# Transposes of u into the bank of x and z, and the second half of z behind the convolution, in a vision block with a Mamba mixer and a mixture of experts

## Chip, cores and metric

One NeuronCore of a Trainium2 chip runs the whole block in one launch. The metric is the device time of that launch in microseconds (us), the median of several runs.

## What is computed

Sixteen images of 3 x 256 x 256 become grey and pass two Scharr filters; half the sum of the absolute edges is `h`, 256 tokens of 256 features an image. Then `h = h + mixer(layernorm(h))` and `h = h + experts(layernorm(h))`. The mixer, a state space model with 8 heads of 64, in short:

```
proj = u @ w_in.T
z, x, B, C, dd_dt, dd_A, trap, angles = split(proj)
A = min(-softplus(dd_A), -1e-4);  dt = softplus(dd_dt + dt_bias);  tr = sigmoid(trap)
theta = cumsum(tanh(angles) * dt * pi)
alpha = exp(A*dt);  beta = (1-tr)*dt*alpha;  gamma = tr*dt
base_t = B_t * (x_{t-1}*beta + x_t*gamma)
s_t = s_{t-1}*alpha + base_t          (32 of its 128 states rotated by theta)
y_t = sum(s_t * C_t) + D * x_t
out = (y * silu(z)) @ w_out.T
```

The experts are a shared one and the best two of eight, each `silu(t @ w1.T) @ w2.T`.

## The kernel before

The program has three blocks: a setup, the mixer with grey, convolution and both norms, and the experts. The change touches the mixer alone. It has no scheduler: every engine runs its own program, and semaphores order them. The recurrence is written as attention: for each head a 256 x 256 (lower triangular) matrix of scores times decays is made and multiplied with the inputs. Operands of products are split into a high and a low fp16 half, and `split3` (L321 to L323) does a product as three matmuls: high by high, high by low, low by high.

One table, ORDER, sets the order of work on all engines. In step s (`step`, L397) each engine goes through the table's names and runs those pieces that it has, each for its own image: stage A (grey, split, conv, ln1, u) for image s+2, stage B (the projections and gates) for s+1, stage C (the heads, the output product and its residual sum) for s, stage D (the second norm and the expert logits) for s-1. So a piece's place in the table is its place on each engine that has such a piece.

```
ORDER = ["k0", "turn", "dx", "h0", "ln2", "uT", "n2", "y0", "k1", "grey", "pa", "y1", "k2", "split", "pb",
         "px", "t3", "y2", "k3", "pc", "z0", "cg", "lg", "w", "y3", "xg", "xb", "th", "z1", "t1", "sin", "conv",
         "bt", "ln1", "xi", "u", "t2"]
```

The pieces and lines that matter here:

- `turn` (L872 to L880): TensorE transposes u, the normalized image, with 4 matmuls (L878) into a bank; `uT` copies it out, high half on ScalarE (L496), low half on VectorE (L699).
- `k0` to `k3`: two heads each. TensorE broadcasts the cumulative log decays (L989) and makes the scores (L997, L999); ScalarE makes decays (L567, L568), GpSimd masks them (L634), VectorE adds the unrotated scores (L797) and multiplies with the decays (L803). `y0` to `y3` (L970 to L972) multiply with the inputs.
- `pa`, `px`, `z0`, `z1`: projections of u. `pa` gives the gate logits (128x56 matmuls), then the columns of B and C that are rotated, copied out on ScalarE (L509), then the plain ones. VectorE adds the bias (L711), ScalarE takes absolute value, exponential and logarithm (L512, L514, L516), and VectorE goes on at L716. `z0` and `z1` are the halves of z, each 6 matmuls of 512 columns into bank R2, read by ScalarE as a silu (L543).
- `y1` and `y3` of VectorE end the gating of half the heads each (L814, L816). `th` makes the angles (L957 to L960), which VectorE reduces (L772, L775) and ScalarE turns into sines (L548). `t1` transposes the gated output (L1021), `conv` is the two filters for image s+2 (24 split matmuls and 4 with L867), and `t2` the product with w_out, whose residual sum on VectorE is L828.
- `ln1` sums the absolute edges (L689), takes moments and lets GpSimd make 1/sqrt (L594, L596); `u` is the normalization (L669).

Banks: R3 holds the transposed u, then the gate logits and the unrotated scores, and at the end of a step the output of `t2`. R2 holds x's first half, z's first, z's second.

Of the kernel before, what the change touches and what calls it, by code (L numbers as in the profile page):

```python
# [24 lines left out]
ACT = mybir.ActivationFunctionType  # L25
ALU = mybir.AluOpType
AX = mybir.AxisListType

P = 128
NIMG, W = 16, 256  # L30
# [6 lines left out]
KC, HC = W // P, HID // P  # L37
# [12 lines left out]
S_U, S_W = 64.0, 256.0  # L50
# [34 lines left out]
def build(nc, x, consts, taps, edge_taps, w_in, w_out, bias_row, d_row, w_gate, w_ffn, slot_init, out):  # L85
    root = ExitStack()
    with root:
# [27 lines left out]
        m["s_lo"] = root.enter_context(nc.semaphore("mixer_weights_lo"))  # L115
        setup_block(nc, m, x, consts, taps, edge_taps, w_in, w_out, bias_row, d_row, w_gate)
        mixer_block(nc, m, x, w_ffn)
        expert_block(nc, m, consts, w_ffn, out)

# [198 lines left out]
def split3(pe, out, a, b, start, stop):  # L318


    pe.matmul(out, a[0], b[0], start=start, stop=False, skip_group_check=True)  # L321
    pe.matmul(out, a[0], b[1], start=False, stop=False, skip_group_check=True)  # L322
    return pe.matmul(out, a[1], b[0], start=False, stop=stop, skip_group_check=True)  # L323


def mixer_block(nc, m, x, w_ffn):
    with ExitStack() as ctx:
# [3 lines left out]
        R0, R1, R2, R3, CB, GA, GB, YB = bank  # L331
# [9 lines left out]
        s_ut, s_uh, s_ul = sem("uT_psum"), sem("uT_hi"), sem("uT_lo")  # L341
# [3 lines left out]
        s_sz = sem("silu_z")  # L345
# [6 lines left out]
        s_cumc = sem("cum_sbuf")  # L352
        s_th, s_rnd, s_fr, s_sin, s_bt, s_ct = (sem(n) for n in (
            "theta_psum", "theta_round", "theta_frac", "sincos", "B_rotated", "C_rotated"))
        s_gp, s_g0s, s_full = sem("g0_and_sums_psum"), sem("g0_sbuf"), sem("scores_full")
# [6 lines left out]
        s_h, s_h0 = sem("h_done"), sem("residual_kept")  # L362
# [11 lines left out]
        def wait(eng, s, v):  # L374

            if not isinstance(v, int) or v > 0:
                eng.wait_ge(s, v)
# [7 lines left out]


        ORDER = ["k0", "turn", "dx", "h0", "ln2", "uT", "n2", "y0", "k1", "grey", "pa", "y1", "k2", "split", "pb",
                 "px", "t3", "y2", "k3", "pc", "z0", "cg", "lg", "w", "y3", "xg", "xb", "th", "z1", "t1", "sin", "conv",
                 "bt", "ln1", "xi", "u", "t2"]
        STAGE = {n: "A" for n in ("grey", "split", "conv", "ln1", "u")}  # L390
        STAGE.update({n: "C" for n in ("k0", "k1", "k2", "k3", "y0", "y1", "y2", "y3", "w", "t1", "t2", "dx")})
# [76 lines left out]
        def _(act):  # L468
            A = nc.scalar.activation
# [23 lines left out]
            def uT(b, p):  # L493
                act.wait_ge(s_ut, b + 1)
                wait(act, s_pz, 2 * b)
                A(m["uT"][0], R3[:, :].rearrange("p (k t) -> p k t", k=KC), ACT.Copy, scale=S_U).then_inc(s_uh, 1)  # L496

            def w(b, p):

# [39 lines left out]
            def z(mt):  # L539
                def piece(b, p):  # L540
                    act.wait_ge(s_pz, 2 * b + mt + 1)
                    wait(act, s_og, 2 * (b - 1))
                    A(m["sz"][p][:, mt], R2[:, :], ACT.Silu, scale=inv).then_inc(s_sz, 1)  # L543
                return piece
# [33 lines left out]
            def t3(b, p):  # L578
                act.wait_ge(s_nt, b + 1)
                wait(act, s_lg, b)  # L580
                A(m["xnT"], R1[:, :].rearrange("p (k t) -> p k t", k=KC), ACT.Copy).then_inc(s_ntc, 1)

            program(act, dict(grey=grey, split=split, conv=conv, h0=h0, uT=uT, w=w, pa=pa, pb=pb, pc=pc, px=px, cg=cg, z0=z(0),
                              z1=z(1), sin=sin, t1=t1, t3=t3,
                              **{f"k{j}": pair(j) for j in range(4)}))
# [65 lines left out]
        def _(dve):  # L651
            v = nc.vector
            STT, TS, TT = v.scalar_tensor_tensor, v.tensor_scalar, v.tensor_tensor
# [42 lines left out]

            def uT(b, p):
                nw(s_uh, b)
                STT(m["uT"][1], R3[:, :].rearrange("p (k t) -> p k t", k=KC), S_U, m["uT"][0], ALU.mult,  # L699
                    ALU.subtract).then_inc(s_ul, 1)  # L700

            def w(b, p):
# [87 lines left out]
            def pair(j):  # L790
                def k(b, p):
                    for i in range(2):
                        n = NH * b + 2 * j + i
                        dve.wait_ge(s_sc, n + 1)
                        if i == j == 0:
                            nw(s_g0s, b)
                        TT(G[i][:, 0:384], G[i][:, 0:384], m["g0"][p], ALU.add).then_inc(s_full, 1)  # L797
                    for i in range(2):
                        n = NH * b + 2 * j + i
                        dve.wait_ge(s_mask, n + 1)  # L800
                        dve.wait_ge(s_full, n + 1)
                        wait(dve, s_y, n - 1)
                        TT(m["mt"][i], G[i][:, 0:384], m["dec"][i], ALU.mult).then_inc(s_mt, 1)  # L803
                return k

            def half(b, p, hh):

                cols = slice(hh * W, (hh + 1) * W)
                dve.wait_ge(s_y, NH * b + 4 * hh + 4)
                if hh == 0:  # L810
                    wait(dve, s_ot, 2 * b)
                    dve.wait_ge(s_dx, 2 * b + 2)
                y = YB[:, :].rearrange("p (m n) -> p m n", m=2)
                TT(m["og"][:, :, cols], y, m["xs"][p][:, :, cols], ALU.add).then_inc(s_yd, 1)  # L814
                dve.wait_ge(s_yd, 2 * b + hh + 1)
                TT(m["og"][:, :, cols], m["og"][:, :, cols], m["sz"][p][:, :, cols], ALU.mult).then_inc(s_og, 1)  # L816
# [28 lines left out]
            for lo, w32, hi in m["low_parts"]:  # L845
                STT(lo, w32, S_W, hi, ALU.mult, ALU.subtract).then_inc(s_lo, 1)
            program(dve, dict(grey=grey, split=split, ln1=ln1, u=u, uT=uT, w=w, pa=pa, pb=pb, pc=pc, cg=cg, th=th, bt=bt, xi=xi, t1=t1, t2=t2, ln2=ln2, n2=n2, lg=lg, y1=lambda b, p: half(b, p, 0),
                              y3=lambda b, p: half(b, p, 1), **{f"k{j}": pair(j) for j in range(4)}))

        @block.tensor  # L850
        def _(pe):
            mm = nc.tensor.matmul
            wi, wo, uT = m["wi"], m["wo"], m["uT"]
# [16 lines left out]

            def turn(b, p):
                pe.wait_ge(s_u, 2 * b + 2)  # L872
                wait(pe, s_h, b - 1)
                wait(pe, s_cumc, b)
                wait(pe, s_g0s, b)
                for k in range(KC):
                    for mt in range(2):
                        last = nc.tensor.transpose(R3[:, k * W + mt * P:k * W + (mt + 1) * P],  # L878
                                                   m["u"][:, mt, k * P:(k + 1) * P], m["ident"])
                last.then_inc(s_ut, 1)  # L880

            def proj_t(o, c, n):
                for k in range(KC):
                    last = split3(nc.tensor, o, [w[:, k, c:c + n] for w in wi], [u[:, k, :] for u in uT], k == 0, k == KC - 1)
                return last

            def proj(o, mt, c, n):
                for k in range(KC):
                    last = split3(nc.tensor, o, [u[:, k, mt * P:(mt + 1) * P] for u in uT],
                                  [w[:, k, c:c + n] for w in wi], k == 0, k == KC - 1)  # L890
                return last

            def pa(b, p):
                if isinstance(b, int) and b == 0:
                    pe.wait_ge(s_lo, 4)
                pe.wait_ge(s_uh, b + 1)
                pe.wait_ge(s_ul, b + 1)
                proj(R3[:, 384:384 + NM], 0, C_M, NM)
                proj(R3[:, 384 + NM:384 + 2 * NM], 1, C_M, NM).then_inc(s_pm, 1)
                wait(pe, s_fr, b)  # L900
                proj_t(R0[:, 0:W], C_BR, P)
                proj_t(R0[:, W:2 * W], C_CR, P).then_inc(s_pr, 1)
                proj_t(R1[0:96, 0:W], C_BN, 96)
                proj_t(R1[0:96, W:2 * W], C_CN, 96).then_inc(s_pn, 1)
# [143 lines left out]
            def lg(b, p):  # L1048
                pe.wait_ge(s_ntc, b + 1)
                for mt in range(2):  # L1050
                    for k in range(KC):
                        last = mm(R1[:, mt * NE:(mt + 1) * NE], m["xnT"][:, k, mt * P:(mt + 1) * P], m["wg"][:, k, :],
                                  start=k == 0, stop=k == KC - 1, skip_group_check=True)
                last.then_inc(s_lg, 1)

            program(pe, dict(conv=conv, turn=turn, pa=pa, px=px, cg=cg, th=th, z0=z(0), z1=z(1), t1=t1, t2=t2, t3=t3, lg=lg,
                             **{f"k{j}": pair(j) for j in range(4)}, **{f"y{j}": pair_y(j) for j in range(4)}))

# [578 lines left out]
```

## Time and profile before

| | |
|---|---|
| median of 3 runs | 1299.04 us (1298.2 to 1299.7) |
| profiled execution, its own time | 1298.11 us |
| its span | 1296.1 us |
| TensorE busy (PE) | 1170.7 us, 90% |
| VectorE busy (DVE) | 797.0 us, 61% |
| ScalarE busy (ACT) | 697.0 us, 54% |
| GpSimd busy (POOL) | 492.2 us, 38% |
| mean granted clock of TensorE | 0.935 |

PE is TensorE's matmuls, PEclk the clock that it was granted as a share of 2.4 GHz. Idle time "<-" something was ended by that. Starts are in us from the start of the span.

### The profile page before, as it was taken

The numbers are of one execution on the slowest core, as the hardware profiler recorded it, in microseconds if no ns is written. First come the engines' busy times: TensorE is split into PE (matmuls) and PEld (weight loads), VectorE is DVE, ScalarE is ACT, GpSimd is POOL, SyncE is SP. The second block draws the span as 40 slices with busy tenths as digits, with TensorE's granted clock in tenths as the row PEclk, the third lists the DMA queues.
The fourth block names the chain that finished last, engine by engine and source line by source line (L and its number), as shares of the span: only waits on it lengthen the run. The fifth ranks groups of instructions, "written<-read, shape, count | busy, mean of one in ns | idle before, by whom it ended". The sixth has DMA issues, their size and how long they took to land. (4 is left out here: it accounts for less than half of the span.)

```text
span 1296.1 us, 29057 instructions
## 1 busy us (share of the span) xinstructions
PE 1170.7 (90%) x9822; PEld 1005.7 (78%) x9823; DVE 797.0 (61%) x1515; ACT 697.0 (54%) x1288; POOL 492.2 (38%) x531
## 2 busy tenths in 40 slices
PE   2698888898888899888768999999999999999998
PEld 1477777787777777777657899899999999999997
DVE  6578888887888888877837764333333333333332
ACT  2566655666655666655515775444444444444443
POOL 0323434323433333333300775144444444444421
PEclk9888888998888998888958999999999999999999
DMA  5111122221022222011212653123333333332325
GB/s 169 41 58 40 36 74 74 75 73 53 23 70 73 73 73 73 14 60 50 65 45 71 211 190 122 50 41 49 49 49 49 49 49 49 49 49 49 57 42 163
DMA packets 61987, 88.97 MB, mean 69 GB/s; under 512 B 8882, under 2 KB 52578, under 8 KB 61874
## 3 DMA queue, kind: packets, MB, share of 16 engines
q1 hardware_dynamic: 44290, 65.64, 15.8%
q0 software_dynamic: 17072, 20.61, 10.0%
q10 hardware_dynamic: 576, 2.09, 0.5%
q8 instruction: 29, 0.48, 0.1%
q14 instruction: 20, 0.16, 0.0%
HBM read 56.41 MB, written 26.88 MB: 64 GB/s over the span
## 5 line engine op out<-in xcount | busy, mean ns | idle before, releaser
L323 PE MATMUL bank<-scratch,ffn_lo 128*128 128x256 f16 x1008 | 277.6, 275 | 0.0
L1370 ACT ACTIVATE scratch<-bank 128x512 f32<-128x512 f32 x220 | 130.8, 595 | 260.2 <-PE bank L323 245.4
L1416 DVE SCALAR_TENSOR_TENSOR scratch<-scratch 128x512 f16<-128x512 f32 x220 | 152.4, 696 | 171.0 <-ACT scratch L1375 171.0
L321 PE MATMUL bank<-scratch,ffn_hi 128*128 128x256 f16 x880 | 241.3, 274 | 7.0 <-DVE scratch L1409 7.0
L321 PE MATMUL bank<-ffn_hi,scratch 128*128 (+1 forms) x880 | 239.9, 273 | 1.8 <-DVE scratch L1424 1.8
L322 PE MATMUL bank<-scratch,ffn_hi 128*128 128x256 f16 x880 | 241.3, 274 | 0.0
L323 PE MATMUL bank<-ffn_hi,scratch 128*128 (+1 forms) x880 | 239.9, 273 | 0.0
L322 PE MATMUL bank<-ffn_lo,scratch 128*128 (+1 forms) x880 | 239.9, 273 | 0.0
L1337 POOL DMA_INDIRECT h_sum<-scratch x78 | 125.7, 1611 | 206.8 <-DVE scratch L1431 194.9
L321 PE MATMUL bank<-scratch 128*128 128x256 f16 (+3 forms) x512 | 153.6, 311 | 27.1 <-PEq L178 24.1
L322 PE MATMUL bank<-scratch 128*128 128x256 f16 (+3 forms) x512 | 154.1, 309 | 0.0
L323 PE MATMUL bank<-scratch 128*128 128x256 f16 (+3 forms) x512 | 153.0, 307 | 0.0
L1375 ACT ACTIVATE scratch<-scratch 128x512 f16<-128x512 f32 x220 | 138.5, 629 | 8.9
L634 POOL TENSOR_SCALAR_AFFINE_SELECT ffn_lo<-ffn_lo 128x256 f32<-128x256 f32 x128 | 52.9, 415 | 184.9 <-ACT ffn_lo L568 184.3
L1431 DVE TENSOR_SCALAR scratch<-bank,scratch 128x256 f32<-128x256 f32 x78 | 34.1, 479 | 128.2 <-PE bank L323 128.2
L323 PEld LDWEIGHTS bank<-scratch,ffn_lo 128*128 (+1 forms) x1008 | 99.6, 99 | 12.6
L321 PEld LDWEIGHTS bank<-scratch,ffn_hi 128*128 (+1 forms) x880 | 86.6, 98 | 18.5 <-DVE scratch L1409 4.3
L567 ACT ACTIVATE ffn_lo<-bank,ffn_lo 128x256 f32<-128x256 f32 x128 | 60.8, 475 | 73.4 <-PE bank L989 73.1
L1330 POOL DMA_INDIRECT scratch<-x_rows,scratch x78 | 79.1, 1014 | 54.6 <-issue 22.5
L321 PEld LDWEIGHTS bank<-ffn_hi,scratch 128*128 128x128 f16 x880 | 86.1, 98 | 11.7 <-issue 2.3
L321 PEld LDWEIGHTS bank<-scratch 128*128 128x128 f16 (+1 forms) x512 | 56.1, 110 | 50.0 <-issue 28.9
L322 PEld LDWEIGHTS bank<-scratch,ffn_hi 128*128 (+1 forms) x880 | 86.6, 98 | 10.4
(216 smaller groups left out, 2575.3 us busy)
## 6 DMA issues: line engine op xcount, KB each, us to landing
scratch<-in_x SPq DMA_DIRECT2D x16, 768.0 KB, 5.9
scratch<-in_w_ffn SPq DMA_DIRECT2D x16, 640.0 KB
ffn_lo<-in_w_ffn SPq DMA_DIRECT2D x16, 512.0 KB, 5.0
h_sum<-ffn_lo SPq DMA_DIRECT2D x16, 256.0 KB, 4.2
x_rows<-ffn_lo SPq DMA_DIRECT2D x16, 256.0 KB, 4.4
scratch<-x_rows SPq DMA_DIRECT2D x16, 256.0 KB
scratch<-h_sum SPq DMA_DIRECT2D x16, 256.0 KB, 2.9
ffn_hi<-scratch SPq DMA_DIRECT2D x8, 448.0 KB, 6.3
```

The costliest lines, as they stand in the source:

```text
L321: pe.matmul(out, a[0], b[0], start=start, stop=False, skip_group_check=True)
L322: pe.matmul(out, a[0], b[1], start=False, stop=False, skip_group_check=True)
L323: return pe.matmul(out, a[1], b[0], start=False, stop=stop, skip_group_check=True)
L567: A(m["dec"][i][:, 0:W], cb, ACT.Exp, scale=-1.0, bias=m["cumc"][p][:, 0, hd:hd + 1])
L634: g.affine_select(out=v, in_=v, compare_op=ALU.is_ge, fill=0.0, base=0, pattern=[[0, 2], [1, P]], channel_multiplier=-1).then_inc(s_mask, 1)
L1330: pool.indirect_dma_start(xt[i % 2][:, h, :], None, m["xd"], col(ids, 2 * (i - S1) + h)).then_inc(s_xg[i % 2], 16)
L1337: pool.indirect_dma_start(m["h_dram"], col(ids, 2 * (i - S1) + h), ysb[i % 2][:, h, :], None, compute_op=ALU.add).then_inc(s_add, 16)
L1370: A(hs[n % 2], H[n][:, :], ACT.Silu, scale=inv1).then_inc(s_silu, 1)
L1375: A(hT[r][0][:, 2 * n:2 * n + 2, :], hs[n % 2].rearrange("p (c t) -> p c t", c=2), ACT.Copy, scale=S_FH).then_inc(s_hh, 1)
L1416: STT(hT[r][1][:, c, :], hs[n % 2].rearrange("p (c t) -> p c t", c=2), S_FH, hT[r][0][:, c, :], ALU.mult, ALU.subtract).then_inc(s_hl, 1)
L1431: last = v_.tensor_scalar(ysb[r][:, h, :], Y[:, h * W:(h + 1) * W], gate[:, bass.ds(2 * i - (2 * S1 - h), 1)], None, ALU.mult)
```

## The change

Three edits. `turn` writes bank R2 in place of R3 (and both halves of `uT` read it there); with that it waits for the silus of z of the images before (`s_sz`), which read R2 last, and no longer for the residual sum (`s_h`), the cumulative decays and the unrotated scores of R3. The wait for the residual sum goes ahead of the first matmul of `pa`, which is now the first to write R3. And `z1` moves in the table from ahead of `t1` to behind `conv`.

```
@@ ORDER
-                 "px", "t3", "y2", "k3", "pc", "z0", "cg", "lg", "w", "y3", "xg", "xb", "th", "z1", "t1", "sin", "conv",
+                 "px", "t3", "y2", "k3", "pc", "z0", "cg", "lg", "w", "y3", "xg", "xb", "th", "t1", "sin", "conv", "z1",
                  "bt", "ln1", "xi", "u", "t2"]
@@ scalar, uT
-                A(m["uT"][0], R3[:, :].rearrange("p (k t) -> p k t", k=KC), ACT.Copy, scale=S_U).then_inc(s_uh, 1)
+                A(m["uT"][0], R2[:, :].rearrange("p (k t) -> p k t", k=KC), ACT.Copy, scale=S_U).then_inc(s_uh, 1)
@@ vector, uT
-                STT(m["uT"][1], R3[:, :].rearrange("p (k t) -> p k t", k=KC), S_U, m["uT"][0], ALU.mult,
+                STT(m["uT"][1], R2[:, :].rearrange("p (k t) -> p k t", k=KC), S_U, m["uT"][0], ALU.mult,
@@ tensor, turn
                 pe.wait_ge(s_u, 2 * b + 2)
-                wait(pe, s_h, b - 1)
-                wait(pe, s_cumc, b)
-                wait(pe, s_g0s, b)
+                wait(pe, s_sz, 2 * b)
                 for k in range(KC):
                     for mt in range(2):
-                        last = nc.tensor.transpose(R3[:, k * W + mt * P:k * W + (mt + 1) * P],
+                        last = nc.tensor.transpose(R2[:, k * W + mt * P:k * W + (mt + 1) * P],
                                                    m["u"][:, mt, k * P:(k + 1) * P], m["ident"])
@@ tensor, pa
                 pe.wait_ge(s_uh, b + 1)
                 pe.wait_ge(s_ul, b + 1)
+                wait(pe, s_h, b - 1)
                 proj(R3[:, 384:384 + NM], 0, C_M, NM)
```

On TensorE, at the end of a step, before: the last matmuls of `th`, then `z1` (512 columns), `t1` (L1021) and the first matmul of `conv`.

```order
L960 MATMUL bank<-scratch,ffn_hi 128x128
L321 MATMUL bank<-scratch 128x512
L322 MATMUL bank<-scratch 128x512
L323 MATMUL bank<-scratch 128x512
L321 MATMUL bank<-scratch 128x512
L322 MATMUL bank<-scratch 128x512
L323 MATMUL bank<-scratch 128x512
L1021 MATMUL bank<-scratch,ffn_lo 128x128 x8
L321 MATMUL bank<-scratch 128x256
```

The same place after the change (lines below the table's edits are one or two lower in number):

```order
L958 MATMUL bank<-scratch,ffn_hi 128x256
L959 MATMUL bank<-scratch,ffn_hi 128x128
L1020 MATMUL bank<-scratch,ffn_lo 128x128 x8
L321 MATMUL bank<-scratch 128x256
L322 MATMUL bank<-scratch 128x256
```

`t1` now follows `th` at once, and the six 512-column matmuls stand between the last of `conv` and the first of `t2`.

On ScalarE at the end of the same step, before: the mixer's slice of expert weights (L501), the silu of `z1` (L543), the copies of `t1` (L575), the sine (L548), the absolute values of `conv` (L485, L486) and the table load for the exponentials of `k0`.

```order
L501 ACTIVATE ffn_hi<-ffn_lo 128x1024
L543 ACTIVATE ffn_hi<-bank 128x512
L575 ACTIVATE ffn_lo<-bank 128x512 x2
L548 ACTIVATE ffn_hi<-ffn_hi 128x1024
L485 ACTIVATE scratch<-bank 128x256
L486 ACTIVATE bank<-bank 128x256
L485 ACTIVATE scratch<-bank 128x256
L486 ACTIVATE bank<-bank 128x256
L567 ACT_TABLE_LOAD
```

After the change:

```order
L501 ACTIVATE ffn_hi<-ffn_lo 128x1024
L575 ACTIVATE ffn_lo<-bank 128x512 x2
L548 ACTIVATE ffn_hi<-ffn_hi 128x1024
L485 ACTIVATE scratch<-bank 128x256
L486 ACTIVATE bank<-bank 128x256
L485 ACTIVATE scratch<-bank 128x256
L486 ACTIVATE bank<-bank 128x256
L543 ACTIVATE ffn_hi<-bank 128x512
L567 ACT_TABLE_LOAD
```

The sine (L548) and the silu come in the other order, and no table load is added between them. VectorE, GpSimd and the DMA queues keep their order.

## Rows read from the trace of the kernel before

**Rows 1.** Busy time by stretch: PE, PEld, DVE, ACT, POOL, then PEclk, DMA.

```profile
56.90:638.00 581.10, 515.94 (x4025) 424.59 (x4023) 480.88 (x953) 351.72 (x720) 206.23 (x285) 0.89 0.19 58
...
680.00:1296.10 616.10, 604.20 (x5498) 541.56 (x5498) 266.84 (x440) 315.77 (x515) 274.87 (x223) 0.99 0.34 76
```

**Rows 2.** PE's waits up to 600 us: us in total, times, longest.

```profile
PE bank L878 <- DVE scratch L669: 48.7, 15, 4.7
```

**Rows 3.** PE in order of time in one step: start, us, engine, line.

```profile
406.71 0.50 PE L999 MATMUL bank<-ffn_lo,ffn_hi 64*128 64x128 f32 x4
410.72 1.08 PE L878 MATMUL bank<-scratch 128*128 128x128 f32 x4 [3.51 <-DVE scratch L669]
412.07 0.69 PE L970 MATMUL bank<-ffn_hi,ffn_lo 128*128 128x64 f32 x2 [0.27 <-DVE ffn_lo L803]
...
415.85 0.86 PE L999 MATMUL bank<-ffn_lo,ffn_hi 64*128 64x128 f32 x4
```

**Rows 4.** DVE in order of time in the same step.

```profile
409.14 0.88 DVE L669 TENSOR_SCALAR scratch<-scratch 128x256 f32<-128x256 f32 x2 [1.00 <-POOL scratch L596]
409.95 0.68 DVE L828 SCALAR_TENSOR_TENSOR ffn_lo<-bank,scratch 128x512 f32<-128x512 f32 x1
...
411.48 1.00 DVE L803 TENSOR_TENSOR ffn_lo<-bank,ffn_lo 128x384 f32<-128x384 f32 x2
...
414.83 0.73 DVE L669 TENSOR_SCALAR ffn_lo<-ffn_lo,scratch 128x256 f32<-128x256 f32 x2 [0.74 <-POOL scratch L596]
416.75 1.03 DVE L797 TENSOR_TENSOR bank<-bank,scratch 128x384 f32<-128x384 f32 x2 [1.18 <-PE bank L999]
...
422.37 0.19 DVE L716 SCALAR_TENSOR_TENSOR scratch<-scratch 128x32 f32<-128x32 f32 x1 [2.17 <-ACT scratch L516]
```

**Rows 5.** DVE's waits from 60 to 600 us: us in total, times, longest.

```profile
DVE scratch L716 <- ACT scratch L516: 31.3, 14, 2.4
DVE bank L797 <- PE bank L999: 19.3, 15, 3.7
```

**Rows 6.** Stretches at the lower clock: start:end, length, PE busy, PEclk, DMA, GB/s.

```profile
335.64:342.47 6.83, 6.83 (x45) 0.50 0.00 0
...
178.63:188.87 10.24, 8.99 (x52) 0.50 0.00 0
...
410.74:417.56 6.82, 6.55 (x40) 0.50 0.00 0
...
605.30:612.10 6.80, 6.80 (x45) 0.50 0.01 2
```

**Rows 7.** PE in order of time: the start of turn in five steps.

```profile
179.62 1.09 PE L878 MATMUL bank<-scratch 128*128 128x128 f32 x4 [3.52 <-DVE scratch L669]
...
218.15 0.63 PE L878 MATMUL bank<-scratch 128*128 128x128 f32 x4 [2.90 <-DVE scratch L669]
...
333.98 0.63 PE L878 MATMUL bank<-scratch 128*128 128x128 f32 x4 [2.94 <-DVE scratch L669]
...
372.03 0.63 PE L878 MATMUL bank<-scratch 128*128 128x128 f32 x4 [2.93 <-DVE scratch L669]
...
603.18 0.63 PE L878 MATMUL bank<-scratch 128*128 128x128 f32 x4 [2.34 <-DVE scratch L669]
```

**Rows 8.** PE, then DVE, in order of time around z1 and t1.

```profile
396.88 0.38 PE L321 MATMUL bank<-scratch 128*128 128x512 f16 x1
...
398.18 1.04 PE L1021 MATMUL bank<-scratch,ffn_lo 128*128 128x128 f32 x8
...
397.12 0.69 DVE L816 TENSOR_TENSOR ffn_lo<-ffn_lo,ffn_hi 128x512 f32<-128x512 f32 x1
```

**Rows 9.** POOL in order of time: k0's masks in the step of rows 3.

```profile
408.99 0.89 POOL L634 TENSOR_SCALAR_AFFINE_SELECT ffn_lo<-ffn_lo 128x256 f32<-128x256 f32 x2
```

**Rows 10.** ACT in order of time: the rotary copy and the gates' first.

```profile
418.88 0.60 ACT L509 ACTIVATE scratch<-bank 128x512 f32<-128x512 f32 x1 [1.46 <-PE bank L323]
420.24 0.23 ACT L512 ACTIVATE scratch<-scratch 128x32 f32<-128x32 f32 x1 [0.76 <-DVE scratch L711]
```

## Prediction

> **What bounds the kernel now.** I read the stretches first, then the waits, then one step of the first stage in order of time on each engine, and last TensorE's granted clock around it.
>
> The stretches [rows 1] show two stages. From 56.9 to 638 us the mixer runs its steady steps: TensorE is busy 515.9 of 581.1 us at a mean granted clock of 0.89, VectorE 480.9. From 680 us to the end the experts run, TensorE busy 604.2 of 616.1 us at 0.99. The change touches the first alone, and the second is bound by matmuls that stay as they are. So only the mixer's repeating steps, 14 of some 38.5 us, can give anything.
>
> TensorE's largest wait there is the one at the transposes of u (turn), 48.7 us in 15 turns up to 600 us [rows 2]. That looks like the prize. In order of time it is not. In one step TensorE ends k0 at 406.71 + 0.50 = 407.2, stands still for 3.51 us, starts turn at 410.72 and, after 0.27 us, starts y0 at 412.07 [rows 3]. VectorE over the same time is nearly gapless: u at 409.14 to 410.02, the residual sum (L828) at 409.95 to 410.63, then k0's two pairs of instructions, of which the second pair (L803) runs from 411.48 to 412.48 [rows 4]. So turn waited for the residual sum, but y0 waits for the first L803 of that pair, done at about 412.0, which no part of the change brings forward. And the sum ends only 0.61 us behind u, without which turn cannot start at all.
>
> Thus VectorE's own order sets the pace, plus its waits. Two matter: 31.3 us for the logarithm of the gates (L716) and 19.3 us for k1's scores (L797), each in 14 or 15 steps [rows 5]. In the step shown L797 stands 1.18 us and L716 2.17 us [rows 4]. The first of these is TensorE's doing, and there the clock comes in.
>
> **The clock around turn.** Around each of the 14 turns from 102.75 to 603.18 us the granted clock goes from 2.4 to 1.2 GHz (1.00 to 0.50) once, during or after the standstill, and stays there for 6.8 us (10 of them) or 10.2 us (4). The earliest fall stands 1.0 us before turn's start (178.63 against 179.62), the latest 1.7 us after (335.64 against 333.98) [rows 6, 7], the last turn apart; the step shown falls at 410.74. In it y0 and k1 run wholly at the lower level: from 412.07 to 415.85 + 0.86 = 416.7, 4.6 us [rows 3], where at full level it would be about half, 2.3 us. VectorE could take k1 at 414.83 + 0.73 = 415.56 and gets it at 416.75: the 1.18 us.
>
> **The change, part by part.**
> 1. Turn writes the bank R2 and no longer waits for the residual sum. It then waits for u: start 410.1 for 410.72, 0.6 us earlier. Direct gain 0: y0 waits for L803, and the copies of the transposed u wait their turn on VectorE, behind k0.
> 2. The wait on the residual sum now stands ahead of pa. Pa follows k1, 6 us after the sum ended at 410.63. Cost 0. The new wait on the silu of z's second half: t2, k0 and the pause stand between that projection and turn. Cost 0.
> 3. z1 moves behind the convolution: 6 matmuls, 396.88 to 398.18, 1.30 us. It covered the time in which VectorE gates the last heads (L816, to 397.81) [rows 8]. Without it t1 starts at about 397.9 instead of 398.18: t1 and conv come 0.3 us earlier, TensorE has a new pause of 1.0 us ahead of t1, and t2 and k0 come 1.3 - 0.3 = 1.0 us later. None of it is on the path: t2 is done before k0, so before 408.2, and L828 reads it at 409.95; k0's masked decays are ready at 408.99 + 0.89 = 409.9, become 410.9, and are read from 411.48 on, the second half a little later [rows 9, 4]. The cover is thin, 0.6 us or so. ScalarE's silu goes behind the absolute values, with no further table load by the order above: silu and the sine stand under one. Cost 0.
> 4. What is left is the standstill ahead of turn: from 407.2 + 1.0 = 408.2 to 410.1, 1.9 us for 3.5, and in its place 1.0 ahead of t1 and 1.3 between turn and y0.
>
> **The sum.** The trace has no step with such a standstill, so I bound it. The lower end is 0: the clock falls at the same instants. The upper end is no fall at all, below. I take between: TensorE's work ends 1.0 us later, so I let the fall keep its distance from that end and come 1.0 us later too. Falls spread evenly from 1.0 before to 1.7 after turn's old start become 0.0 to 2.7. Only what lies beyond y0's start, 1.35 us after turn's old start, does good: each us that y0 and k1 run at full level takes 1 us from k1's end. Before, that is 0.35 x 0.35 / 2 / 2.7 = 0.02 us a step, after 1.35 x 1.35 / 2 / 2.7 = 0.34; the difference x 14 steps = 4.5 us. Not all of it arrives: behind k1 comes the gates' chain, and ScalarE takes it up only behind the copy of the rotary columns (L509), with 0.76 us to spare [rows 10]; that copy waits for projections which now lie deeper in the slow stretch. I take two thirds, 3.0 us. Further, the 4 steps with 10.2 us at half clock are those that fall earliest. L716 waits up to 2.4 us there for 2.17 [rows 5, 4]. With later falls they become short ones: 4 x 0.23 = 0.9 us. Sum 3.9 us. The profiled execution's own time is 1298.1 (span 1296.1 and 2.0 around it), so 1294.2; the median of the runs stands 0.9 above it: **1295.1 us**, a ratio of 0.997.
>
> **The rivals.**
> - *Nothing happens.* The clock falls as before, or what k1 gains the copy L509 takes back. For it: turn gains only 0.6 us, VectorE's order is untouched, and step lengths differ little with the instant of the fall, 38.05 us for the latest and 38.53 for one of the earliest [rows 7]. Against it: that difference does have the right sign. Time 1299 (1296.5 to 1300.5).
> - *The clock stays up.* Standing 1.9 us may be too little for a fall. Then L797's 1.18 us go in all steps: 14 x 1.18 = 16.5, and up to 1 us of L716: 1298.1 - 17.5 = 1280.6, or 1281.5 as a median. Against it: the last turn, at 603.18, came after only 2.34 us of standstill, and the clock fell 2.1 us later with transposes and y0 between [rows 7, 6]. The Trainium skill, TensorE: Matmul & The Clock Gate, section Why this matters for your kernels, advises against long pauses of TensorE between bursts; by that rule alone this rival is the case. The same page, in the part on PE-mode transpose, says that transposes do not engage the full clock as other matmuls do; by that, turn in the middle of the pause would not help, and the forecast's fall stays. The turn of 603.18 agrees with the latter. A partial version (no fall in some of the steps) gives 1285 to 1291.
> - *Slower.* The later work pushes the slow stretch over pa, and it lasts 10.2 us in most steps. Then the rotary projections end later than the gates' logits are ready, ScalarE's chain starts late, and VectorE's 2.17 us become 2.4 and more. The price by rows is what parts an early from a late fall, 0.48 us a step [rows 7], at ten further steps 4.8 us: 1304. A fellow of it at the same place: k0, 1.0 us later, ends the 0.6 us of cover of the masks; 0.4 x 14 gives the same. It decides from the point where more than half of the stretches are long, or L803 of k0 waits for GpSimd.
>
> **How the numbers follow.** Forecast 0.50, nothing 0.25, clock up (wholly or partly) 0.11, slower 0.14. A measurement of this kernel can tell 0.2%, 2.6 us, from no change. The forecast's own range, 1291 to 1298, has about four fifths of its chance below 1296.4; with the clock rival faster comes to 0.51. Same takes a fifth of the forecast, most of the second case and a little of the slower one: 0.37. Slower keeps 0.12. The range reaches from the partial clock case to the lower half of the slower one: 1287 to 1301.5.
>
> **What would show it.** In the profile after: turn's wait down to some 1.9 us, released by u's normalization; a pause of about 1.0 us ahead of t1 and about 1.2 ahead of y0; conv 0.3 us earlier and k0 1.0 later against VectorE's th; the number and length of slow stretches (14, nearly all 6.8 us), with falls from 0 to 2.7 us behind turn's old place; L797 waiting 1.18 us in fewer steps, 19.3 us in all down to 14 or 15; steps of 38.2 us on average. I am wrong if the clock stays up in many steps (far faster), if L797's sum is unchanged (nothing), or if L803 of k0 waits for GpSimd or L716's sum grows past 33 us (slower).

## The result

| | before | after |
|---|---|---|
| median of 6 runs each | 1299.37 us | 1286.11 us |
| lowest to highest | 1296.71 to 1300.87 | 1284.97 to 1294.55 |
| profiled execution, its own time | 1298.11 us | 1285.63 us |
| span | 1296.1 us | 1283.6 us |
| mean granted clock of TensorE | 0.935 | 0.952 |

The ratio is 0.991 with a 95% interval of 0.989 to 0.9935: faster by 0.65 to 1.1%, where 0.997 was forecast. On the 1299.04 us from which the forecast went, that is 1287.6 us, just inside the range; the median as measured, 1286.11, lies 0.9 us below its low end of 1287. The forecast's own range, 1291 to 1298, does not hold it.

The page of the profile after: its span, TensorE's busy time and the granted clock in 40 slices.

```profile
span 1283.6 us, 29043 instructions
...
PE 1154.4 (90%) x9822; PEld 990.2 (77%) x9823; DVE 795.6 (62%) x1515; ACT 695.8 (54%) x1288; POOL 492.4 (38%) x531
...
PEclk9889889998888999899769999999999999999999
```

TensorE is busy 16.3 us less with as many matmuls (x9822 in both): some of them ran at the higher clock. The stretches after, as [rows 1, 6]; columns: length, PE, PEld, DVE, ACT, POOL, then PEclk, DMA, GB/s.

```profile
56.90:630.00 573.10, 503.16 (x4038) 410.58 (x4035) 482.81 (x964) 352.75 (x726) 210.77 (x293) 0.93 0.19 59
670.00:1283.60 613.60, 601.13 (x5487) 539.45 (x5484) 263.83 (x433) 314.42 (x513) 274.89 (x223) 1.00 0.32 73
290.43:300.67 10.24, 9.25 (x54) 7.79 (x54) 7.89 (x19) 3.80 (x11) 4.41 (x8) 0.50 0.00 0
...
447.44:450.85 3.41, 3.41 (x28) 2.88 (x28) 2.63 (x7) 1.88 (x5) 1.75 (x4) 0.50 0.00 0
140.24:147.07 6.83, 6.30 (x40) 5.68 (x41) 4.74 (x13) 2.08 (x6) 2.04 (x5) 0.50 0.01 4
```

The mixer's mean clock went from 0.89 to 0.93, the experts' hardly moved (0.99 and 1.00). The three short stretches are slow ones, one of each length that now occurs: 10.2, 3.4 and 6.8 us. The length of 3.4 us is new around turn.

TensorE's waits after up to 600 us, as [rows 2], in total, times, longest:

```profile
PE bank L876 <- DVE scratch L669: 26.9, 16, 4.7
PE bank L969 <- DVE ffn_lo L803: 24.2, 26, 1.7
...
PE bank L1020 <- DVE ffn_lo L816: 12.0, 14, 1.6
```

Turn's wait went from 48.7 us in 15 turns to 26.9 in 16, and what it lost stands in two new places, ahead of y0 (L969) and ahead of t1 (L1020), as foreseen. VectorE's waits after, as [rows 5]:

```profile
DVE scratch L716 <- ACT scratch L516: 30.6, 14, 2.4
...
DVE bank L797 <- PE bank L998: 11.9, 8, 3.7
...
DVE ffn_lo L803 <- POOL ffn_lo L634: 4.6, 14, 0.6
```

L797's wait fell from 19.3 us in 15 waits to 11.9 in 8. None of VectorE's other waits moved by as much as 1.5 us.

Two steps of the changed kernel show how. The first, TensorE in order of time, as [rows 3]: the clock is at full level until 447.44.

```profile
442.00 0.50 PE L998 MATMUL bank<-ffn_lo,ffn_hi 64*128 64x128 f32 x4
443.87 0.66 PE L876 MATMUL bank<-scratch 128*128 128x128 f32 x4 [1.36 <-DVE scratch L669]
445.86 0.43 PE L969 MATMUL bank<-ffn_hi,ffn_lo 128*128 128x64 f32 x2 [1.34 <-DVE ffn_lo L803]
...
448.31 0.86 PE L998 MATMUL bank<-ffn_lo,ffn_hi 64*128 64x128 f32 x4
```

VectorE over the same time, as [rows 4]:

```profile
443.07 0.74 DVE L669 TENSOR_SCALAR scratch<-scratch 128x256 f32<-128x256 f32 x2 [0.99 <-POOL scratch L596]
443.73 0.68 DVE L828 SCALAR_TENSOR_TENSOR ffn_lo<-bank,scratch 128x512 f32<-128x512 f32 x1
...
445.25 1.01 DVE L803 TENSOR_TENSOR ffn_lo<-bank,ffn_lo 128x384 f32<-128x384 f32 x2
...
448.61 0.85 DVE L669 TENSOR_SCALAR ffn_lo<-ffn_lo,scratch 128x256 f32<-128x256 f32 x2 [0.78 <-POOL scratch L596]
449.38 1.01 DVE L797 TENSOR_TENSOR bank<-bank,scratch 128x384 f32<-128x384 f32 x2
...
454.99 0.19 DVE L716 SCALAR_TENSOR_TENSOR scratch<-scratch 128x32 f32<-128x32 f32 x1 [2.17 <-ACT scratch L516]
```

Turn starts after 1.36 us of standstill (3.51 in the step of before), 0.06 us behind the end of u (443.81) and no longer behind the residual sum. y0 starts 1.99 us later, on L803, and runs at the upper level with its matmuls 0.11 us apart. VectorE reaches k1's L797 at 449.38 with no wait at all. The second step, TensorE with an early fall, 0.85 us behind turn's start:

```profile
405.63 0.66 PE L876 MATMUL bank<-scratch 128*128 128x128 f32 x4 [1.53 <-DVE scratch L669]
407.62 0.69 PE L969 MATMUL bank<-ffn_hi,ffn_lo 128*128 128x64 f32 x2 [1.34 <-DVE ffn_lo L803]
...
411.40 0.86 PE L998 MATMUL bank<-ffn_lo,ffn_hi 64*128 64x128 f32 x4
```

Here y0 takes nearly twice as long (from 407.62 to 410.4, where the first step needs 445.86 to 447.4). k1's scores end at 412.26, and L797 waits 1.18 us for them as it did before the change. k1 itself runs nearly all at the lower level in both steps: that y0 runs at the upper one is enough. From turn to the end of k1 the first step needs 5.3 us and the second 6.6.

Between the 14 turns from 101.74 to 592.63 us lie 13 steps: the six in which L797 does not wait for k1's scores (0.07 us in one of them) take 36.95, 37.38, 37.39, 37.31, 36.98 and 35.97 us (the last of them has less work for the images ahead), the seven others 37.97 to 38.99. Before, the steps took 38.05 to 38.92. Taken image by image, the six are 8.8 us shorter together than the same six before, the seven others 0.8. The last of the six gives 2.5 of it, more than its waits explain. Slow stretches: one of 10.2 us, six of 6.8, five of 3.4, and two turns without any, against four and ten.

Where the 12.5 us of span come from, by the starts of turn and of the experts' first transposes: 1.0 ahead of the first of these turns (102.75 to 101.74), 9.5 between the first and the last (500.43 to 490.89), 3.2 from the last to the experts (75.35 to 72.14), and the experts themselves take 1.3 more. Turn now stands earlier in its step, which alone moves some 0.6 us from the end to the front of this count: counted by the start of y0 the figures are 0.4, 9.5 and 3.9.

### The profile page after: what moved, and what is told of

It is laid out like the page before. It is cut to its first block and busy times, and to the rows that moved or that the text cites. A ratio compares the mean times of both kernels' runs of the same rounds, so it can differ in the third digit from the quotient of the medians.

```text
span 1283.6 us, 29043 instructions
## 1 busy us (share of the span) xinstructions
PE 1154.4 (90%) x9822; PEld 990.2 (77%) x9823; DVE 795.6 (62%) x1515; ACT 695.8 (54%) x1288; POOL 492.4 (38%) x531
## 5 line engine op out<-in xcount | busy, mean ns | idle before, releaser
L321 PE MATMUL bank<-scratch 128*128 128x256 f16 (+3 forms) x512 | 149.8, 304 | 27.4 <-PEq L178 24.1
L322 PE MATMUL bank<-scratch 128*128 128x256 f16 (+3 forms) x512 | 150.6, 303 | 0.0
L323 PE MATMUL bank<-scratch 128*128 128x256 f16 (+3 forms) x512 | 149.8, 301 | 0.0
L321 PEld LDWEIGHTS bank<-ffn_hi,scratch 128*128 128x128 f16 x880 | 86.1, 98 | 13.3 <-issue 4.0
L323 PEld LDWEIGHTS bank<-ffn_hi,scratch 128*128 128x128 f16 x880 | 86.1, 98 | 10.0
```

## The experiments

Each was timed in turns with the kernel before on the same chip (median 1299.17 us beside e1 to e4, 1298.88 beside e5 to e9); "steps" are those from turn to turn in its trace, the first turns left out as above.

**e1: waits and bank alone.** z1 back in its old place; all else of the change stays.

```
-                 ... "xb", "th", "t1", "sin", "conv", "z1",
+                 ... "xb", "th", "z1", "t1", "sin", "conv",
```

Expected: 

> The change's waits and bank alone: turn in R2, free of the residual sum, z1 at its old place ahead of t1. Clock theory (the gain comes only from a later, shorter or missing fall of TensorE's clock, by which k1's scores are ready sooner): the standstill ahead of turn shrinks from 3.5 to 2.9 us only and k0 ends where it ended, so the falls come at the same distance and the time is 1296 to 1299 us, the L797 wait 17 to 19 us in 60 to 600. Rival (turn's freedom is what counts, whatever the clock does): 1286 to 1290 us with the falls as before.

Measured: 1299.22 us, ratio 1.0003 (0.9985 to 1.002). VectorE's wait for k1's scores:

```profile
DVE bank L797 <- PE bank L998: 18.9, 14, 3.7
```

That is 0.2 us above the range expected for the time, and inside that for the wait. Turn's standstill is 2.6 us in most steps, 0.6 less than before, and of 14 slow stretches none is shorter than 6.8 us. The freedom from the residual sum, the first part of the change, is worth nothing that can be measured by itself.

**e2: the order alone.** The kernel before with z1 behind conv.

Expected: 

> The change's order alone: z1 behind the convolution, turn still in R3 and still behind the residual sum. Clock theory: k0 ends 1.0 us later, turn starts where it did, standstill 2.5 us; falls come up to 1.0 us later and some are short, so part of the gain is there: 1289 to 1295 us, and L797 waits 13 to 17 us in 60 to 600. Rival (freedom of turn counts): 1299 us.

Measured: 1292.87 us, ratio 0.9955 (0.9936 to 0.9973). The standstill is 1.9 us on average (2.5 expected), two slow stretches around turn are of 3.4 us and one turn has none.

```profile
DVE bank L797 <- PE bank L999: 16.4, 13, 3.7
```

So the order alone gives about half, and the two edits together twice that, though the other alone gives nothing. Both shorten the same pause: turn's standstill over the 14 turns is 3.1 us before, 2.5 in e1, 1.9 in e2 and 1.4 in the changed kernel. The slow stretches that are gone or only 3.4 us long number 0, 0, 3 and 7. So the pause shrinks evenly and the gain does not.

Not all of e2's gain lies in the repeating steps. Of the 7.3 us by which its span is shorter, 4.7 lie between the first and the last of these turns and 3.9 behind the last, from turn to the experts (71.40 for 75.35); the rest of the program takes 1.3 more. In e1, whose last turn still has a slow stretch, that end takes 75.92 us; in e3 below, which has none there and leaves z1 in place, 72.64.

**e3: the pause filled in the kernel before.** 12 matmuls whose result nobody reads, ahead of turn, from the time when R2 is free.

```
+            def filler(bk, n):
+                for _ in range(n):
+                    mm(bk[:, :], wi[0][:, 0, 0:P], wi[0][:, 0, 0:512], start=True, stop=True, skip_group_check=True)
+
             def turn(b, p):
+                wait(pe, s_sz, 2 * b)
+                filler(R2, 12)
                 pe.wait_ge(s_u, 2 * b + 2)
```

Expected: 

> The kernel before with 12 matmuls of 512 columns (2.6 us at full clock, their result is never read) in the standstill between k0 and turn, into R2; order, bank and waits of turn stay. Clock theory: the clock falls in few or none of the steps, the L797 wait of 1.18 us goes in nearly all, steps of about 37.2 us, 1299 - 14 x 1.2 = 1282 us, at most 1286. Rival (freedom of turn or a later k0 counts): nothing of the change is in it, so 1299 us, or a little more where turn comes late.

Measured: 1284.61 us, ratio 0.9884 (0.9862 to 0.9905). Nothing of the change is in it, and it gains at least as much as the change. TensorE in one of its steps; L884 is turn:

```profile
439.51 0.63 PE L884 MATMUL bank<-scratch 128*128 128x128 f32 x4 [0.52 <-issue]
440.86 0.43 PE L976 MATMUL bank<-ffn_hi,ffn_lo 128*128 128x64 f32 x2 [0.72 <-DVE ffn_lo L803]
```

k1's L797 waited nowhere after the first step; the four waits of L797 in 60 to 600 us, 5.5 us, are the first step's and three of k3's (see e4). Three turns still had a late fall, of 3.4 us. In three other steps the clock fell some 15 us behind turn instead, for 6.8 us, and these take 39.2 to 39.4 us for 36.5 to 37.5. So neither turn's bank, nor its waits, nor z1's place is needed for the gain: more work for TensorE in the pause ahead of turn gives it.

**e4: both pauses filled in the changed kernel.** 6 such matmuls ahead of turn, 4 behind it into R0, behind a wait on `s_fr`. `filler` is that of e3.

```
             def turn(b, p):
+                wait(pe, s_sz, 2 * b)
+                filler(R2, 6)
                 pe.wait_ge(s_u, 2 * b + 2)
                 wait(pe, s_sz, 2 * b)
...
                 last.then_inc(s_ut, 1)
+                wait(pe, s_fr, b)
+                filler(R0, 4)
```

Expected: 

> The changed kernel with 6 such matmuls ahead of turn (into R2) and 4 behind it (into R0, in the pause ahead of y0). Clock theory: no fall in the 14 steps, each of them 36.9 to 37.4 us as the changed kernel's steps without an early fall, against 38.4 in the other seven: 1286 - 7 x 1.1 = 1278 us, 1276 to 1282. Rival (the clock's falls are a by-product): 1286 us or slower, since the fillers can only be in the way.

Measured: 1278.46 us, ratio 0.9831 (0.9802 to 0.9861). None of the 14 turns has a slow stretch around it. VectorE's wait for scores in 60 to 600 us:

```profile
DVE bank L797 <- PE bank L1006: 5.6, 4, 1.6
```

One of the four is in the first step, the three others are new, 1.27 to 1.39 us: in 3 of 14 steps the clock fell some 15 us behind turn, and those steps take 38.9 us for 36.8 to 37.4 (the last one, with less work, 36.1). There TensorE had stood still ahead of y2 (L977), and then k3's scores came late:

```profile
262.72 0.43 PE L977 MATMUL bank<-ffn_hi,ffn_lo 128*128 128x64 f32 x2 [1.79 <-DVE ffn_lo L803]
```

```profile
266.88 1.03 DVE L797 TENSOR_TENSOR bank<-bank,scratch 128x384 f32<-128x384 f32 x2 [1.28 <-PE bank L1006]
```

The expectation had no fall at all. And this standstill is not peculiar to the three steps: ahead of y2 TensorE stands 1.7 to 2.0 us in 13 of the 14 steps, and in ten of them the clock did not fall.

**e5: this pause filled too.** To e4, 7 more ahead of y2, into R3.

```
                     elif j == 2:
                         pe.wait_ge(s_yd, 2 * b + 1)
+                        pe.wait_ge(s_mi, min(b + 2, NIMG) if isinstance(b, int) else b + 2)
+                        wait(pe, s_h, b)
+                        filler(R3, 7)
```

Expected: 

> The changed kernel with fillers around turn and 7 more ahead of y2, where TensorE stands 1.8 us for L803 and the clock fell in 3 of 14 steps, each 1.8 us longer than its neighbours. Clock theory: those falls go too, 14 even steps of 37.1 us, 1278.5 - 3 x 1.8 = 1273 us, 1270 to 1276. Rival: nothing at y2 depends on the clock: 1278 us.

Measured: 1275.78 us, ratio 0.9821 (0.980 to 0.984). All steps take 36.7 to 37.5 us, and none has a fall at y2. From its page of the profile:

```profile
span 1274.6 us, 29607 instructions
...
PEclk9899999999999999999769999999999999999999
```

It is faster than the kernel before and the changed one: its interval does not touch the changed kernel's, and neither does e4's. Between e4 and e5 the intervals overlap; that y2's filler pays is seen in the steps of the trace, not in the times. Five steps have a fall of 3.4 us some 23 us behind turn, and are no longer for it (37.3 to 37.5 us).

**e6: the front pause alone.** The changed kernel with the 6 ahead of turn, without the 4 behind it; against e4:

```
                 last.then_inc(s_ut, 1)
-                wait(pe, s_fr, b)
-                filler(R0, 4)
```

Expected: 

> The changed kernel with the 6 unread matmuls ahead of turn only; the pause ahead of y0 stays. Clock theory: most of the falls of the first seven steps go, since the work up to turn is now gapless, but the pause of 1.3 us ahead of y0 with the transposes before it may still let the clock fall in a few: 1279 to 1284 us.

Measured: 1283.54 us, ratio 0.9895 (0.987 to 0.9921). Around its 15 turns from 65 us on three falls are left, one early (1.3 us behind turn, in the first of them), two late and short; three falls came at y2. Its profiled execution took 1281.0 us, the median 2.6 more: this kernel's runs spread from 1281.0 to 1288.6. The traces of e4 and e6 have the same span, 1279.2 us, so what parts their medians by 5 us is not to be seen in them.

**e8: k0 late without any move.** 5 unread matmuls (1.08 us) ahead of k0 in the kernel before.

```
                     if j == 0:
+                        pe.wait_ge(s_sz, 2 * b + 2)
+                        filler(R2, 5)
                         pe.wait_ge(s_rowl, b + 1)
```

Expected: 

> The kernel before with 5 unread matmuls of 512 columns (1.08 us) ahead of k0; order, banks and waits of turn untouched. k0 ends 1.1 us later, as in the changed kernel, the standstill ahead of turn shrinks by as much. Clock theory: as the order alone gave (1292.9 us), 1290 to 1296 us, with some falls of 3.4 us or none and L797 at 13 to 17.5 us in 60 to 600. Rival (it is z1's new place itself, or what ScalarE does earlier by it, that gives): 1299 us or slower.

Measured: 1295.83 us, ratio 0.9974 (0.9956 to 0.9992). That is e2's effect without z1 moved, at somewhat over half its size; the two intervals overlap.

```profile
DVE bank L797 <- PE bank L1005: 14.0, 11, 3.7
```

Three stretches around turn are of 3.4 us and two turns have none (behind one of them the clock fell at y2 instead), as a later k0 should give. The wait shrinks by 5.3 us against 2.9 in e2. From the first to the last of these turns e8 wins 6.0 us and e2 4.7, though two of e8's steps take 39.3 and 39.9 us. What it lacks lies behind the last turn, which still has a slow stretch of 6.8 us: this end is not shorter (75.95 us for 75.35) where e2's is by 3.9, and the experts take 2.3 us more. The median lies at the upper end of what I expected.

**e9: k0 later still.** 10 in place of 5 (2.2 us); against e8:

```
-                        filler(R2, 5)
+                        filler(R2, 10)
```

Expected: 

> The same with 10 ahead of k0 (2.2 us). Two things pull. Clock theory: the standstill is some 1.0 us, most falls go and with them up to 14 x 1.2 = 17 us. The cover of k0's masks (0.6 to 1.1 us by the prediction): k0's decays are ready 2.2 us later, L803 then waits for GpSimd 1.0 to 1.5 us a step, +14 to +21 us. If the cover is as thin as that, 1295 to 1305 us and a wait of L803 on L634 of over 15 us in 60 to 600 (4.8 before); if it is thicker, 1282 to 1288 us and that wait below 8.

Measured: 1296.88 us, ratio 0.9976 (0.9961 to 0.9992). Both forces are seen:

```profile
DVE ffn_lo L803 <- POOL ffn_lo L634: 12.2, 24, 1.1
...
DVE bank L797 <- PE bank L1005: 4.9, 2, 3.6
```

The wait for scores is down by 14.4 us, and what is left of it is in the first two steps, yet the time is down by 2 only. GpSimd's masks now come late: 12.2 us for 4.8, of which 7.2 stand at k0's L803, which waited nowhere for them before (the 4.8 are all k2's). Small waits of VectorE add the rest (L669 for GpSimd 3 us more together, the angles 2.7, the edges 2.4). Two expectations failed. The masks did not reach 15 us, and most falls did not go: 12 of 14 turns still have one, but 8 of these are of 3.4 us and 11 stand 2.7 us or more behind turn, where they cost L797 nothing. So k0 may come 1.0 us later for nothing, and not 2.2. The mean granted clock of e9's profiled execution, 0.954, is that of the changed kernel (0.952), which is 12 us faster: the clock is worth here only what waits for it.

## Why the prediction was right, and where its size was off

The direction, the place and the wait that shrinks were right; the change gained about three times the forecast. The ratio lies in the range only because the range was drawn out to the partial form of the rival "the clock stays up" (1285 to 1291), which together with its full form was given a chance of 0.11. So the direction was foreseen, and that the size fell inside the range is in good part luck.

1. *Turn's freedom, direct gain 0.* Right: e1. Turn does wait for u alone now.
2. *The moved waits, cost 0.* Right: neither pa nor turn waits for them in the trace after.
3. *z1 moved, cost 0.* Right in its parts. t1 now stands 0.8 us for L816 in this step (1.0 foretold):

```profile
432.12 1.09 PE L1020 MATMUL bank<-scratch,ffn_lo 128*128 128x128 f32 x8 [0.82 <-DVE ffn_lo L816]
```

   and k0's masks come at 444.14 and 444.76, end at 445.17 and are read from 445.25 and 445.7 on:

```profile
444.14 0.41 POOL L634 TENSOR_SCALAR_AFFINE_SELECT ffn_lo<-ffn_lo 128x256 f32<-128x256 f32 x1 [1.18 <-ACT ffn_lo L568]
444.76 0.41 POOL L634 TENSOR_SCALAR_AFFINE_SELECT ffn_lo<-ffn_lo 128x256 f32<-128x256 f32 x1 [0.21 <-ACT ffn_lo L568]
```

   k0's L803 waits for its masks neither before nor after; the 4.8 and 4.6 us of L803 for GpSimd are k2's. That the cover is thin is shown by e9, where k0's L803 waits 7.2 us in 10 waits.
4. *The standstill.* 1.9 us foretold, 1.0 to 1.6 measured in the steady steps, 0.3 at the last turn.
5. *The term of the sum that was too small* is "the difference x 14 steps = 4.5 us" and the "two thirds" after it. I let the falls spread evenly from 0.0 to 2.7 us behind turn's old start, each with its full slow stretch, and so gave no step the whole 1.18 us but the latest. Seen from turn's new start the twelve falls stand from 0.2 to 3.8 us behind it, five of them beyond 3.2; taking off the 0.6 us by which turn is earlier, these lie 2.6 to 3.2 behind its old place, at or beyond the end of my spread. The rule itself, that a fall keeps its distance from the end of k0, holds on average: 3.6 us before and after. What failed is the spread. The distances ran from 2.4 to 4.6 us before and run from 1.8 to 5.4 after, and two turns have no fall at all. In six steps the 1.18 us went whole: about 7 us. In the five steps with a late fall the slow stretch is 3.4 and not 6.8 us long. That was not thought of, and it fits that the discount for the rotary copy was not needed: with a short slow stretch the projections come in time. ScalarE in the step of 443.87, as [rows 10]:

```profile
451.75 0.60 ACT L509 ACTIVATE scratch<-bank 128x512 f32<-128x512 f32 x1 [1.87 <-PE bank L323]
452.86 0.23 ACT L512 ACTIVATE scratch<-scratch 128x32 f32<-128x32 f32 x1 [0.52 <-DVE scratch L711]
```

   The copy still has 0.52 us to spare where it had 0.76. So nothing had to be taken off.
6. *The long stretches, 0.9 us.* Three of four went; L716's wait fell by 0.7 us. Right.
7. *What the sum left out:* the last step and the end of the mixer, 3.2 us. The last turn's slow stretch is gone, and L797 behind it waits 0.45 us for 1.64. e1 does not shorten this end at all, e2 does (3.9 us), and e3, with no slow stretch there and z1 in its old place, by 2.7. So most of it comes where that slow stretch is gone; the rest was not taken apart.

Of the rivals, "nothing happens" and "slower" are out. "The clock stays up" was half the truth: it does in two of 14 turns, and in five the fall comes too late to cost L797 anything. The price of "slower" took 0.48 us a step from two steps with an early and a late fall; but the steps behind the turns of 372.03 and 488.04, with falls 1.16 and 1.20 us behind turn, take 38.69 and 38.19 us. So steps differ by as much with the fall at the same place, and two of them could not give that price. The Trainium skill, TensorE: Matmul & The Clock Gate, section Why this matters for your kernels, advises against long pauses between bursts; by that alone the changed kernel should have kept its clock in all steps. Its trace says otherwise: with a standstill of 1.2 to 1.6 us, the transposes and a second standstill of 1.0 to 1.4 us, twelve of 14 turns still saw a fall. Only with both pauses filled (e4, e5) did none.

What stays open: which of the works around turn (the transposes, the 64-column matmuls of y0, the pause ahead of y0) has a part in the clock's fall. e6 against e4 says that the pause ahead of y0 has some, three falls in 15 turns for none, no more than that. Nor do the runs say why the same standstill ahead of y2 met a fall in three steps of e4 and none in ten, or why the falls around turn come at such different distances: the length of a standstill alone does not decide. And why the experts take 1.3 us more after the change, as they do (1.1 to 1.6) in e1, e2, e3 and e9, was not looked into.

## What to carry to other kernels

A wait of TensorE that is hidden behind another engine's order can still cost, by the clock of the work behind it: ask of each standstill what runs after it, and who waits for that. The largest wait of an engine need not be where the time is. Here 22 us of it went for no direct gain, and 7.4 of the 12.5 us are seen in the wait of another engine for k1, the second piece of TensorE behind turn. Moving needed work into a standstill cost nothing here (e2), and unread matmuls did the same (e3) as long as they did not delay what others wait for (e9).

## What was not expected of the hardware

- A late fall goes with a short slow stretch: the five falls beyond 3.2 us behind turn lasted 3.4 us each, the seven earlier ones 6.8 or 10.2. It is no rule for a distance: in e9 three falls 2.7 to 3.2 us behind turn lasted 6.8 us.
- Once the clock no longer fell around turn, it fell in 3 of 14 steps (e4) behind a standstill of 1.79 us ahead of y2, where TensorE had stood at most 0.5 us in the kernel before. A TensorE that is early at one place stood longer at the next, and in these three steps paid for it there.
- 10 unread matmuls ahead of k0 (e9) and 12 of them in the pause behind it (e3) differ by 12 us of the kernel's time: with the same kind of work, the place decides.
